# One block in place of four, an earlier router, 39 expert tiles, answer rows ordered by position, and an even split of the clip

**Profile.** How to read it: one execution, slowest core, us unless ns; L and a number is a source line. 1 busy time by engine, 2 the same in 40 slices (tenths; PEclk the granted TensorE clock), 3 DMA queues, 4 the chain that set the end, 5 groups by cost and what they waited for, 6 DMA issues and landing times. The chain is left out here.

```text
span 537.7 us, 11446 instructions
## 1 busy us (share of the span) xinstructions
PE 369.2 (69%) x3759; PEld 308.3 (57%) x3761; DVE 307.6 (57%) x851; ACT 223.6 (42%) x422; POOL 261.7 (49%) x354
## 2 busy tenths in 40 slices
PE   1568702369889989889887310499999999998000
PEld 0335402256667767767665210399999999998000
DVE  7688677427788898888865450134343443433044
ACT  2354510045677676666676300154443444433000
POOL 3366521023534687776868674035445455455100
PEclk9998865559999999898898655599999999999555
DMA  5188566715453465454110123567767777762187
GB/s 145 44 251 237 163 196 170 185 55 142 118 137 108 134 158 139 134 146 135 53 47 21 41 78 94 162 202 207 219 207 212 221 206 210 221 209 78 35 236 213
DMA packets 91887, 80.27 MB, mean 149 GB/s; under 512 B 14930, under 2 KB 80950, under 8 KB 89526
## 3 DMA queue, kind: packets, MB, share of 16 engines
q1 hardware_dynamic: 79200, 50.58, 33.8%
q10 hardware_dynamic: 8022, 19.39, 12.9%
q0 software_dynamic: 4608, 9.58, 5.4%
HBM read 56.65 MB, written 22.87 MB: 148 GB/s over the span
## 5 line engine op out<-in xcount | busy, mean ns | idle before, releaser
L1389 POOL DMA_INDIRECT answer_rows<-y,dest x80 | 76.6, 957 | 92.5 <-issue 68.3
L1334 ACT ACTIVATE hidT<-sc,bias 128x256 f32<-128x256 f32 x160 | 64.6, 471 | 79.8 <-PE sc L1301 79.8
L1313 PEld LDWEIGHTS bank<-w2t,hidT 128*128 128x128 f32 x640 | 77.5, 192 | 2.1
L1313 PE MATMUL bank<-w2t,hidT 128*128 128x128 f32 x640 | 77.8, 275 | 0.0
L1301 PE MATMUL sc<-xT,w1t 128*128 128x256 f32 x320 | 77.0, 385 | 0.0
L941 DVE TENSOR_REDUCE mx<-sc 128x8 f32<-128x1024 f32 x64 | 75.1, 1214 | 1.1 <-PE sc L746 1.1
L910 ACT ACTIVATE zE<-sc,lift,alive 128x1024 f32<-128x1024 f32 x64 | 73.5, 1200 | 4.9 <-PE sc L759 4.8
L1120 POOL DMA_INDIRECT queue_rows<-stage,idx x64 | 63.1, 985 | 23.1 <-issue 23.1
L1147 POOL TENSOR_SCALAR zE<-zE 128x1024 f32<-128x1024 f32 x64 | 58.1, 909 | 29.7 <-ACT zE L910 28.3
L746 PE MATMUL sc<-kst,qst 96*128 96x128 bf16 x512 | 42.5, 233 | 29.4 <-DVE bank L1223 18.2
L1301 PEld LDWEIGHTS sc<-xT,w1t 128*128 128x128 f32 x320 | 58.8, 194 | 6.5
(11 more groups left out here) (154 smaller groups left out, 565.7 us busy)
## 6 DMA issues: line engine op xcount, KB each, us to landing
w1t<-in_L_ffn_W SPq DMA_DIRECT2D x40, 256.0 KB, 2.9
w2t<-in_L_ffn_W SPq DMA_DIRECT2D x40, 256.0 KB, 3.4
qst<-q_parts ACTq DMA_DIRECT2D x14, 576.0 KB
kst<-k_parts ACTq DMA_DIRECT2D x42, 192.0 KB
xt<-queue_rows SPq DMA_DIRECT2D x40, 132.0 KB, 2.3
y<-answer_rows SPq DMA_DIRECT2D x16, 256.0 KB, 3.9
k_parts<-parts SPq DMA_DIRECT2D x16, 192.0 KB, 2.6
q_parts<-parts SPq DMA_DIRECT2D x16, 192.0 KB, 2.5
```

Of the source, the lines that this page charges most:

```text
L1313: i = pe.matmul(y_ps[p][:, j * D:(j + 1) * D], hidT[p][:, f, j * P:(j + 1) * P], w2t[t % WB][:, f, :], start=(f == 0), stop=(f == FT - 1))
L1334: i = act.activation(hidT[p][:, f, :], h_ps[p][f // 2][:, (f % 2) * TP:(f % 2 + 1) * TP], ACT.Gelu, bias=bias[t % TB][:, f:f + 1])
L1389: gp.indirect_dma_start(out=answer, out_offset=bass.IndirectOffsetOnAxis(ap=dest[k][:, j:j + 1], axis=0), in_=y[k][:, j, :], in_offset=Non ...
```

**Old kernel.**

- time, median of 3 runs: 540.36 us (538.9 to 541.96)
- the profiled execution: 539.51 us, span 537.7 us
- mean granted TensorE clock: 0.855
- TensorE matmul busy: 369.2 us, 69%
- VectorE busy: 307.6 us, 57%
- ScalarE busy: 223.6 us, 42%
- GpSimd busy: 261.7 us, 49%
- DMA: 80.27 MB, mean 149 GB/s

**Computes.**

```python
def xattn(query, key_value):                  # 16 heads of 8
    q, k, v = heads(query @ Wq + bq), heads(key_value @ Wk + bk), heads(key_value @ Wv + bv)
    attn = clip(einsum('bhqd,bhkd->bhqk', q, k) * 8 ** -0.5, -10000.0, 10000.0)
    return einsum('bhqk,bhkd->bqhd', softmax(attn), v) @ Wo + bo
def ffn(x):                                   # 8 experts, F = 512
    P = softmax(x @ Wg); keep the top 2 and divide by their sum
    return sum_e P_norm[e] * (gelu(x @ W1[e] + b1[e]) @ W2[e] + b2[e])
x = x + tanh(g_xattn) * xattn(layernorm(x), ctx)
x = x + tanh(g_ffn) * ffn(layernorm(x))
```

**Change tried.** All stages now stand in one block, so each engine goes on to its next stage when its own semaphores allow it. To that end:

- All tiles are allocated once; the experts' tiles lie in the old stacks and the last stage's tiles in the exponentials' buffers.
- Each stack is cleared by two whole-tile fills: VectorE clears the first, GpSimd the other three, the last two during the projections. The first four pairs of stacks are loaded during and right after the projections, each when its own group is stored.
- The 1056 KB of idle queue rows are written in the middle of attention, and not at its start.
- Router steps of a group run sooner after its last batch (its rows go out from 6 steps after its last batch on; before, from 10 steps after it on), and the last group is split into two of two batches.
- GpSimd clips heads 0 to 7 in one instruction, VectorE heads 8 to 15.
- There are 39 expert tiles, 40 before. Weights of the first two are loaded ahead of the rows, and ScalarE runs one small Gelu ahead of them.
- Answer rows are numbered position * 32 + batch, so that the last stage reads 2 KB runs (four batches of one position) where it read 512-byte rows.

```diff
-    NT = 2 * T // TP + E
+    NT = 2 * T // TP + E - 1
...
+        def clear_keys(e, i):
+            e.tensor_copy(kst[i][:, :, :].rearrange("p h n -> p (h n)").bitcast(F32),
+                          minus_col[:, 0:1].to_broadcast([P, H * S])).then_inc(filled[i], 1)
+
+        def clear_queries(e, i):
+            e.memset(qst[i][:, :, :].bitcast(F32), 0.0).then_inc(filled[i], 1)
+
+        N_VCONST, N_FIRST = 8, 3
...
+            def first_keys(b, k, g):
+                if b % 2 == 0 and b // 2 < 2:
+                    load_key_stack(sp, b // 2)
+                elif b in (4, 5):
+                    load_key_stack(sp, b - 2)
+
+            def first_queries(b, k, g):
+                if b % 2 == 1 and b // 2 < 2:
+                    load_query_stack(sp, b // 2)
+                elif b in (4, 5):
+                    load_query_stack(sp, b - 2)
+
+            pipeline(sp, [(-2, load), (2, store_key), (1, store_value), (3, store_query),
+                          (6, store_bias), (5, first_keys), (5, first_queries)], NG, XB)
 
         def project_vector(v):
...
+            def fill(b, k, g):
+                if b < 4:
+                    (clear_keys, clear_queries)[b % 2](gp, 2 + b // 2)
+                elif b < 6:
+                    half_rows = slice((b - 4) * E, (b - 3) * E)
+                    gp.memset(padrow[:, half_rows, :], 0.0).then_inc(s_fill, 1)
...
-                def fill_stacks(slots, done):
-                    first = QK_ROWS // STRIP * STRIP
-                    for i in slots:
-                        v.memset(kst[i][first:P, :, :].bitcast(F32), 0.0).then_inc(s_zero, 1)
-                        v.memset(qst[i][first:P, :, :].bitcast(F32), 0.0)
-                    v.wait_ge(s_zero, done + len(slots))
-                    for i in slots:
-                        v.memset(kst[i][M_ROW0:M_ROW0 + NP3, :, :].bitcast(F32), MINUS_ONES)
-
...
+        def constants_vector(v):
+            v.memset(minus_col[:, :], 0.0).then_inc(s_vconst, 1)
+            v.wait_ge(s_vconst, 1)
+            v.memset(minus_col[M_ROW0:M_ROW0 + NP3, :], MINUS_ONES).then_inc(s_vconst, 1)
+            v.memset(zeros_b[:, :], 0.0).then_inc(s_vconst, 1)
+            v.memset(ones_b[:, :], 1.0).then_inc(s_vconst, 1)
+            for i in range(XB):
+                v.memset(cT[i][C:C + 1, :], 1.0).then_inc(s_vconst, 1)
+                v.memset(vp[i][:, :, :, DH:VW], 1.0).then_inc(s_vconst, 1)
+            clear_queries(v, 0)
+            v.wait_ge(s_vconst, 2)
+            clear_keys(v, 0)
+            v.wait_ge(s_const, N_FIRST)
+            v.tensor_copy(ident_b[:, :], ident[:, :]).then_inc(s_vconst, 1)
...
+        SIZE = [GB] * (NG - 1) + [GB // 2] * 2
+        UPTO = [sum(SIZE[:g + 1]) for g in range(len(SIZE))]
+        NR = len(SIZE)
+        GROUP = [g for g in range(NR) for _ in range(SIZE[g])]
+
+        U_RSTD, U_X2, U_X2T, U_LG, U_POS, U_SCAT = 2, 2, 3, 4, 5, 6
+        LAST = B - 1 + U_SCAT + GB
 
...
-            sp.dma_start(queue[DUMMY:QROWS, :].rearrange("(t p) w -> p t w", p=P), padrow[:, 2 * E:4 * E, :]).then_inc(s_idle, 16)
-            for t in range(-2, B):
+            for t in range(-AHEAD + 1, B):
+                if t == -1:
+                    sp.wait_ge(s_bst, 16)
+                    sp.dma_start(bo3[:, :], bo_dram).then_inc(s_bst, 16)
+                if t == B // 2:
+                    sp.wait_ge(s_fill, 6)
+                    sp.dma_start(queue[DUMMY:QROWS, :].rearrange("(t p) w -> p t w", p=P), padrow[:, :, :]).then_inc(s_idle, 16)
...
-                z = zE[b % 2][:, 3 * BANK:4 * BANK]
+                z = zE[b % 2][:, 2 * BANK:4 * BANK]
...
-            def clamp_low(b, n):
-                z = zE[b % 2][:, 2 * n * BANK:(n + 2) * BANK]
-                gp.wait_ge(s_exp, halves(b, n))
+            def clamp_low(b):
+                z = zE[b % 2][:, 0:2 * BANK]
+                gp.wait_ge(s_exp, halves(b, 0))
                 gp.tensor_scalar(z, z, E_TOP, E_LOW, ALU.min, ALU.max).then_inc(s_clampA, 1)
 
             for t in range(-AHEAD, LAST + 1):
...
             for t in range(-AHEAD, LAST + 1):
-                for j in range(GB):
-                    g = group_at(t, U_SCAT + 1 + j)
-                    if g is not None:
+                g = group_at(t, U_RSTD + 1)
+                if g is not None:
+                    tokens(g)
+                for j in reversed(range(GB)):
+                    g = group_at(t, U_SCAT + j)
+                    if g is not None and j < SIZE[g]:
                         scatter_rows(g, j)
-                g = group_at(t, U_RSTD + 1)
-                if g is not None:
-                    tokens(g)
                 if t + AHEAD < B:
                     split_maxima(t + AHEAD)
+                if 0 <= t < B:
+                    clamp_low(t)
                 g = group_at(t, U_RSTD)
                 if g is not None:
                     rstd(g)
-                if 0 <= t < B:
-                    clamp_low(t, 0)
-                    clamp_low(t, 1)
 
         def make_table(v):
 
...
+                gp.iota(stage[i][:, :, :, ROW_C], [[1, GB], [T, 2]], base=(i - SG) * GB, channel_multiplier=B, **exact).then_inc(s_stage0, 1)
...
+            def weights(t):
+                w = t % WB
+                e = sp.value_load(table[0:1, 0, t:t + 1], min_val=0, max_val=E - 1)
                 if t >= WB:
                     sp.wait_ge(s_y, t - WB + 1)
-                sp.dma_start(w1t[w][:, :], W1[bass.ds(e, 1)].rearrange("e d f -> (e d) f")).then_inc(w_in[w], 16)
-                sp.dma_start(w2t[w][:, :, :], W2[bass.ds(e, 1)].rearrange("e (t f) d -> (e f) t d", f=P)).then_inc(w_in[w], 16)
+                sp.dma_start(w1t[w], W1[bass.ds(e, 1)].rearrange("e d f -> (e d) f")).then_inc(w_in[w], 16)
+                sp.dma_start(w2t[w], W2[bass.ds(e, 1)].rearrange("e (t f) d -> (e f) t d", f=P)).then_inc(w_in[w], 16)
+
+            sp.wait_ge(s_table, 1)
+            sp.wait_ge(s_z, 2 * B)
+            weights(0)
+            weights(1)
+            sp.wait_ge(s_pad, 16 * E)
+            sp.wait_ge(s_idle, 16)
+            for i in range(SG):
+                sp.wait_ge(s_scat[i], scattered(NR - SG + (i - NR) % SG))
+            sp.wait_ge(s_table, 2)
+            for t in range(NT):
+                rows(t)
+                if t >= 2:
+                    weights(t)
 
         def experts_tensor(pe):
...
+        def answers_sync(sp):
+            def load(b, k, g):
+                if begun(b - 1):
+                    sp.wait_ge(s_final, b - 1)
+                for n in range(2):
+                    sp.dma_start(y12[k][:, n, :, :], answer[bass.ds(n * T, T), :].rearrange("(s b) d -> s b d", b=B)[:, bass.ds(b * GB, GB), :]).then_inc(s_y12[k], 16)
+
+            for k in range(TB):
+                sp.wait_ge(t_out[k], 32 * len(range(k, NT, TB)))
+            pipeline(sp, [(0, load)], NG, 2)
+
...
+                project_sync(sp)
+                attend_sync(sp)
+                pad_ends(sp, range(0, E // 2))
+                experts_sync(sp)
+                answers_sync(sp)
+
...
+                constants_scalar(act)
+                project_scalar(act)
+                gates_scalar(act)
+                attend_scalar(act)
+                pad_ends(act, range(E // 2, E))
+                experts_scalar(act)
+                answers_scalar(act)
 
...
+                constants_vector(v)
+                project_vector(v)
+                close_projection(v)
+                attend_vector(v)
+                make_table(v)
+                experts_vector(v)
+                answers_vector(v)
```

More of the change, by code:

```diff
@@ L193, in build @@
[L193 to L201, removed]
@@ L202, in build @@
-        bo_s = at("bo_s", [1, NP3, D], BF16)
+        wq_raw = sb("wq_raw", [P, D])
+        wk_raw = sb("wk_raw", [C + 1, D])
+        cin = [sb(f"cin{i}", [P, GB, C]) for i in range(CB)]
+        st1 = [sb(f"st1_{i}", [P, GB, 6]) for i in range(XB)]
+        mv1 = [sb(f"mv1_{i}", [P, GB, 2]) for i in range(XB)]
+        ve1 = [sb(f"ve1_{i}", [P, GB]) for i in range(XB)]
+        rs1 = [sb(f"rs1_{i}", [P, GB]) for i in range(XB)]
+        xn = [sb(f"xn{i}", [P, GB, D]) for i in range(XB)]
+        xnT = [sb(f"xnT{i}", [P, GT]) for i in range(XB)]
@@ new lines, in build @@
+        cT = [sb(f"cT{i}", [C + 1, GT]) for i in range(XB)]
+        qfull = [sb(f"qfull{i}", [P, GT]) for i in range(XB)]
+        rest = [[sb(f"rest{a}{i}", [P, GT]) for a in range(2)] for i in range(XB)]
+        parts = [[sb(f"parts{a}{i}", [P, NP3, GT], BF16) for a in range(2)] for i in range(XB)]
+        vp = [sb(f"vp{i}", [P, GB, H, VW]) for i in range(XB)]
+        nan_sum = sb("nan_sum", [P, 1])
+        b1raw = sb("b1raw", [E * FT, P])
+        bo_raw = sb("bo_raw", [1, D])
+        bo_rest = sb("bo_rest", [1, D])
@@ L216, in build @@
         s_split = sem("s_split")
-        s_bparts = sem("s_bparts")
         s_bst = sem("s_bst")
-        s_bld = sem("s_bld")
-        x_in = [sem(f"x_in{i}") for i in range(XB)]
```

(124 more changed lines are left out.)

639 lines of the change are left out of this document (270 added, 369 removed).

**Outcome.** Faster: a run takes 4.0% less time than it did.

The kernel after takes 518.14 us (median of 4 runs, 515.62 to 521.62) against 539.8 us; the ratio is 0.9598, 95% interval 0.9532 to 0.9664. It is 4% faster, and 38 us slower than the 480 us that were forecast. The profiled execution has a span of 515.2 us against 537.7 us.

What follows compares the result with a forecast made beforehand. The prediction took the span to be bound by its joints, where TensorE stands idle, as much as by its four stages. Savings of 25 + 5 + 17 + 3.7 + 5 + 4, about 60 us, made 480 us, 80% range 463 to 499.

Steps and rivals of the forecast that it cites:

- Attention: Attention loop: VectorE's 1024-column clip at 0.7 us against GpSimd's 1.94 for two pieces lets value products start sooner; 5 us saved.
- The start: Start of attention: clearing moved to GpSimd, earlier stack loads and later idle rows return 25 of about 37 us of idle.
- Router to experts: Between router and experts: no barrier, row load about 5 us after last write, not 11.6; fewer writes left, 10 us; together 17.
- Experts: Expert stage: one tile fewer saves 3.7 us (40 took about 148).
- Answers: Last answer write to first add and loads: the barrier is worth 5 us, longer runs in the loads 4.
- The strongest way to slower: Attention loop: added VectorE clip and stack loads crowding maxima's DMA cost 2 us in each of 32 batches, 544 us; slower 0.02.

**Why the prediction was wrong, and where it was right.**

The direction was right (faster), the size was not: 480 us was forecast, 463 to 499 as the range, and 518.14 us was measured against 539.8. The forecast sum had about 60 us; 22.5 us came in the traces.

**The main cause of the outcome.** Outside attention's steps the change saved 41 us: 16.0 ahead of the first scores with maxima, 12.6 from router to experts, 5.1 in the experts, 7.4 around the answers. Attention gave 18.7 us of it back: the 31 steps from batch to batch took 197.3 us, 178.6 before. Most of that comes from where the sooner router put one VectorE instruction. The norm's statistics, GpSimd's power on them (1.0 us and a short addition ahead of it) and VectorE's shift, which needs the power, all stand at the end of one and the same step, directly ahead of VectorE's clip. VectorE stood still for it 8 times, 12.2 us in all, and TensorE's value products behind it. In one such step TensorE's granted clock fell from 1.00 to 0.50 behind that wait, and 32 value products took 1.64 us, 1.06 in the step before; over all 31 steps the matmuls were busy 160.6 us at a granted clock of 0.94. With that shift moved behind the next step's maxima, and the router's later steps one step later with it, the wait was 2.4 us, the matmuls were busy 153.8 us at 0.97, the 31 steps took 184.0 us and the kernel 505.57 us. Of these 13.3 us, 6.5 lie in the last three steps, which ran at 0.70 to 0.74 in the kernel as changed and hold the shifts of the two halves of the split last group. With the router's old timing put back altogether the steps took 185.0 us and the kernel 510.29 us.

With the shift moved and the idle rows' write also cut into eight pieces the steps took 178.5 us and the kernel 501.17 us. That the steps are then as long as before the change (178.6) is in part chance, since other things in them differ, the split of the clip among them. The write's part belongs to the kernel with the shift moved: there one step took 11.1 us behind the 1056 KB write and 5.7 with pieces; in the kernel as changed the same step took 6.3 us, and how its 18.7 us divide beyond the shift is not shown.

**Attention, forecast 5 us shorter: the step that failed.** The forecast priced the clip alone and took the router's move as free inside the steps: it has no term for what VectorE and TensorE wait for in the router's new place. With the shift moved out of that place the steps got 13.3 us shorter. The clip's size was right (0.69 us for 1024 columns, 0.7 was estimated), and it buys nothing: with the clip split as before, the 31 steps took 194.9 us against 197.3, and with the shift moved 180.8 against 184.0. The reason can be seen in a quiet step of each kernel. Before, GpSimd's two pieces ended 0.93 us after the last exponential, and TensorE's value products began 1.27 us after it; in the kernel after, VectorE's larger clip ends 1.11 us after it and the value products begin 1.25 us after it, as the 1024 columns on VectorE begin late, behind its other work. So 24 us of the 38 that were missed lie in the attention steps. That the direction came out right rests on the other stages, forecast at 55 us together and measured at 41.

**The start, forecast 25 us, measured 16.0.** The waits were named rightly; what was missed is that other transfers would take the place of the one that was moved, and that the projections would get longer.

- The first maxima were said to wait for the idle rows' write. The trace of the kernel before fits that: the write was issued at 90.18 us and landed 17.9 us later, and the maxima could be fetched back at 108.25. But with the write gone from there the wait is 10.97 us, 11.43 before, as the first stack loads now stand ahead of the maxima. With 2.3 MB of these loads moved behind the first maxima it was 0.49 us; and the kernel then took 525.39 us, since the scores and steps behind it waited for the loads instead.
- The normalised rows reached TensorE 5.8 us sooner, but the first scores only moved from 89.75 to 72.81 us, which is less than the 18.4 us of clearing and block change that were taken out. So the projections took some 7 us longer. Part of it shows in VectorE's normalisation, whose 32 instructions took 13.0 us before and 24.8 after. In the groups of both kernels, before and then after:

```profile
L317 DVE TENSOR_SCALAR xn<-x_res,mv,rs 128x128 f32<-128x128 f32 x32 | 13.0, 468 | 8.8 <-POOL rs L347 8.8
```

```profile
L343 DVE TENSOR_SCALAR xn<-x_res,mv,rs 128x128 f32<-128x128 f32 x32 | 24.8, 990 | 4.3 <-POOL rs L390 4.0
```

  The long ones lie beside work of GpSimd. In the timeline after, the first four of the 32 lie beside the clearing of a stack, and the last four beside two subtractions that split the queries and keys, with no clearing near:

```profile
11.35 1.88 POOL L247 COPY kst<-minus_col 128x2048 f32<-128x2048 f32 x1
11.41 2.67 DVE L343 TENSOR_SCALAR xn<-x_res,mv,rs 128x128 f32<-128x128 f32 x4 [2.13 <-POOL rs L390]
...
56.05 1.24 POOL L398 TENSOR_TENSOR parts<-rest,parts 128x512 bf16<-128x512 f32 x1
...
56.35 2.65 DVE L343 TENSOR_SCALAR xn<-x_res,mv,rs 128x128 f32<-128x128 f32 x4
...
57.25 1.15 POOL L394 TENSOR_TENSOR parts<-rest,parts 128x512 bf16<-128x512 f32 x1
```

  Four normalisations took 1.11 us before where GpSimd was idle, and 1.94 beside one such subtraction. So the clearing is only a part of it; the other part is that GpSimd's subtractions now fall beside the normalisation more often. No run took either away from there, so this is read from the overlap and not tested. The Trainium skill, in "SBUF — State Buffer", section "Who interferes with whom", says that GpSimd and VectorE's two-port forms, which tensor_scalar can take, hold a shared pair of ports in turn, each for a whole instruction. The trace agrees: 2.67 us beside the fill of 1.88, 1.11 without. What the longer normalisations cost the projections is not shown either: the granted clock there also fell from 0.95 to 0.91, and the last group waited 4.4 us for a store of query parts to land, 2.6 before.

**Router to experts, forecast 17 us, measured 12.6.** GpSimd's tail of row writes got 8.8 us shorter (34.0 to 25.2; 10 was forecast), by the sooner router: with the old timing put back it was 34.2. From the last write to the first expert transposes the forecast had 5 us; it took 7.9, 11.6 before. SyncE issued the first load of rows 5.7 us after the last write, when that had landed, and the rows were there 2.2 us later. With the router's old timing this stretch took 5.4 us, close to the forecast; there the last of the weights loaded ahead were issued 4.8 us before the last write, in the kernel after 0.7 us before it. That these loads hold the last write up would fit, and is not tested.

**Experts, forecast 3.7 us, measured 5.1.** The tile counted as forecast (one tile is 3.73 us in both traces); the weights of the first two tiles and the Gelu table, loaded ahead, are the likely rest, and no run separates them.

**Answers, forecast 5 + 4 us, measured 7.4.** From the last answer write's start to the first add 5.9 us pass, 13.3 before, so the barrier was worth more than 5. The longer runs in the loads gave nothing: from the first add to the end both kernels take 25.2 us. A load of 256 KB landed in 3.7 us, 3.9 before, and the adds still come in pairs, with 2.8 to 3.2 us of waiting between the pairs (2.2 to 2.5 before). That two buffers hold the next load back until an add has ended would explain it and was not tested. "Perfetto Trace Analysis" of the Trainium skill, section "DMA Optimizations", says that small DMAs, under 2 KB, have a significant overhead each. Runs of 512 bytes inside a load of 256 KB did not set the time here: the packets of the whole kernel fell from 91887 to 84735 and the stage kept its length.

**The strongest way to slower** had VectorE's larger clip and crowded stack loads eat all of the gain. VectorE did become the late engine, but mostly by a wait for another engine: its work grew by 1.2 us in 31 steps (7.2 more for the clip, 5.2 less for the shift), its idle time by 17.5.

**What to carry to other kernels.**

When work moves to an earlier step of a software pipeline, list for each engine what it waits for in its new place, not only what it costs: an instruction of 0.16 us behind another engine's 1.0 us cost 12.2 us of waiting in 31 steps here, and moving it past the next long instruction, with the router's later steps one step later, gave 13.3 us back and kept most of the shorter tail. Look also at what the wait does to TensorE's granted clock behind it. Merging blocks takes out the barriers, but the bytes, landings and queue order that were hidden behind them stay, and a removed wait often reappears at the next consumer of the same transfers. A clip, copy or fill should be split by when each engine can begin its part in the trace, not by even shares.

**What was not expected of the hardware.**

A large transfer on the queue that also carries small urgent ones cost a whole stall, and by a detour. With the shift moved, one write of 1056 KB landed in 8.4 us. SyncE issued it and then waited for two small stores of maxima to land, 8.2 and 6.5 us (3.6 and 5.5 with the write in pieces), so that a 144 KB load of values was issued late and TensorE waited 5.07 us for it. With eight pieces in eight steps that step took 5.7 us, like its neighbours.

VectorE's normalisation more than doubled in time (468 to 990 ns each, on average) while GpSimd cleared tiles that have nothing to do with it, or ran its subtractions. The router's shift went the other way: 932 ns each in the kernel before, where GpSimd's clip ran beside it, and 164 ns in the kernel after.

A short wait of TensorE can cost more than its own length: behind one of 1.68 us its granted clock fell to 0.50 for about three us, the next 32 value products took 1.64 us instead of 1.06 and the next 16 score products 1.89 instead of 1.24. In others of the 8 such steps the granted clock stayed at 1.00.
